# A product of the identity with zeros in TensorE's queue, and side stages placed anew

### Which function is being tuned?

```python
h = tok(x)                                  # mean over 128 hidden channels: (128, 64, 64)
h = concat([cls_tok, h], axis=1)            # 65 tokens for each image
h = h + attn(layernorm(h))
h = h + moe(layernorm(h))                   # 8 experts, the top 2 weighted

# inside attn: after the layernorms, w_in, the convolution and silu give u = xc
dA = delta * A                              # 48 states for each of 128 channels
dB_u = delta * u * Bm
dA_cumsum = exp(reversed cumsum of dA along the tokens)
xs = cumsum(dB_u * dA_cumsum) / (dA_cumsum + 1e-12)
y = einsum('bldn,bln->bld', xs, Cm) + u * D
x = x + (y * silu(res)) @ w_out
# then layernorm, fc1, rfft, complex mixing with Wr and Wi, irfft, fc2
```

### What was edited?

In each step from the fourth on, TensorE issues one more product right after `add_z`: the 128 x 128 identity times a column of zeros (`credit[:, 0:1]`, which is set to 0.0 at the start) read 256 times, added to the first quarter of y. It adds zero, so y is unchanged. There are 45 of them in each of 8 blocks, 360 in all. The turns in the table are new for most side stages; the stages themselves and their waits are the same.

```diff
-EARLY = """yg:1 tail_U:0 tail_A:1 tail_dBu:1 tail_a:4 tail_ax:0 tail_x:0 tail_z:0 tail_y:8 yg_last:7 proj:9 x1:7 hx:6
-    hx_b:15""".split()
+EARLY = """yg:1 tail_U:1 tail_A:2 tail_dBu:2 tail_a:2 tail_ax:1 tail_x:1 tail_z:1 tail_y:8 yg_last:7 proj:10 x1:10
+    hx:10 hx_b:18""".split()
-PRE = """pads:18 turn:13 h_out:16 ln0_c:16 ln0_s:18 ln0_v:19 ln0_r:21 ln0_d:21 ln1_c:22 ln1_s:24 ln1_v:22 ln1_r:24
+PRE = """pads:20 turn:14 h_out:18 ln0_c:19 ln0_s:21 ln0_v:21 ln0_r:21 ln0_d:21 ln1_c:22 ln1_s:23 ln1_v:22 ln1_r:23
...
-LATE = """ln3_c:58 ln3_s:59 ln3_v:60 ln3_r:59 ln3_d:58 f0_a:61 f0_b:64 f0_out:64 dft0:67 dft0_out:70 mix0:70
+LATE = """ln3_c:60 ln3_s:59 ln3_v:62 ln3_r:63 ln3_d:62 f0_a:64 f0_b:67 f0_out:67 dft0:68 dft0_out:68 mix0:69
...
+            def keep_busy(n):
+
+                if n >= 3:
+                    mm(psY4[:, 0, :], w("ident"), credit[:, 0:1].to_broadcast([128, QM]), start=False, stop=False)
+
             def iteration(i, ip, pre, post):
                 pe.wait_ge(s["du_ready"], i * 2 + 2)
                 for n in range(DST):
...
                     side_work_at(3 * n, work, i, ip, pre, post)
                     if n >= 3 or post:
                         add_z(i, n - 3)
+                    keep_busy(n)
                     side_work_at(3 * n + 1, work, i, ip, pre, post)
```

More of the change, by code:

```diff
@@ new lines @@
+PRE = """pads:20 turn:14 h_out:18 ln0_c:19 ln0_s:21 ln0_v:21 ln0_r:21 ln0_d:21 ln1_c:22 ln1_s:23 ln1_v:22 ln1_r:23
+    ln1_d:23 ln1_a:26 ln2_c:30 ln2_s:28 ln2_v:30 ln2_r:28 ln2_d:30 ln2_a:30 res0:31 res0_t:31 res0_g:31
+    res1:36 res1_t:36 res1_g:34 cv0_a:37 cv0_b:41 cv0_t:41 cv0_u:43 cv1_a:43 cv1_b:44 cv1_t:44 cv1_u:44
+    v0:46 v0_abs:47 v1:51 v0_exp:47 v0_rnd:45 v0_err:47 v0_log:47 v0_sum:47 v1_abs:47 bc0:51 v1_exp:47
+    bc0_out:47 bc1:53 v1_rnd:46 v0_du:47 v1_err:47 bc1_out:49 bc_keep:49 v1_log:47 v1_sum:47 dsum:49
+    v1_du:50 d_last:51 d_keep:52""".split()
@@ new lines @@
+LATE = """ln3_c:60 ln3_s:59 ln3_v:62 ln3_r:63 ln3_d:62 f0_a:64 f0_b:67 f0_out:67 dft0:68 dft0_out:68 mix0:69
+    mix0_out:70 fc20:72 fc20_out:73 f1_a:74 f1_b:75 f1_out:76 dft1:75 dft1_out:76 mix1:77 mix1_out:77
+    fc21:84 fc21_out:82 idft:87 hA:82 ln4_c:87 ln4_s:88 ln4_v:88 ln4_r:89 ln4_d:88 hx2:97 logits:93
+    logits_out:91 hid0:94 hid0_out:95 route0:95 hid1:95 hid1_out:95 route1:95 hid2:96 hid2_out:95 route2:95
+    hid3:96 hid3_out:96 route3:95 gelu0:96 pair_exp:96 route4:96 route5:96 comb0:101 comb0_out:98 comb1:102
+    comb1_out:100 pick0:102 gate0:100 pick1:102 gate1:102 pick2:104 gate2:104 pick3:106 gate3:106 acc0_a:109
+    acc0_b:109 fin0:109 hid4:113 hid4_out:114 hid5:113 hid5_out:118 hid6:118 hid6_out:121 hid7:118
+    hid7_out:121 gelu1:121 pick4:123 gate4:122 pick5:127 gate5:127 pick6:129 gate6:130 pick7:136 gate7:138
+    acc1_a:140 acc1_b:140 fin1:141 out_turn:143 out_out:143""".split()
```

### What did one profiled run look like?

The page is one execution under the profiler, slowest core; times in us unless marked ns, Lnnn a source line. Parts: engine busy times, 40 slices in busy tenths (PEclk is TensorE's granted clock), DMA queues, the critical chain, the costliest instruction groups (busy, mean ns, idle before and its releaser), DMA issues.

```text
span 2320.0 us, 32384 instructions
## 1 busy us (share of the span) xinstructions
PE 1647.8 (71%) x11628; PEld 771.8 (33%) x11628; DVE 1749.4 (75%) x1382; ACT 1404.2 (61%) x1767; POOL 1702.0 (73%) x808
## 2 busy tenths in 40 slices
PE   4376777796777777687776778677776866687674
PEld 3142224252433324242342424333342423142251
DVE  1188887788887887888877887888878887888602
ACT  2376556767477665776576764856667674567422
POOL 0289887987888787887779687887779877887600
PEclk7576557777687767876687867866777766577555
DMA  1522542244333332243422342243422342322000
GB/s 64 135 75 81 131 109 56 81 102 102 79 74 91 93 86 78 81 100 95 106 56 81 89 115 80 56 118 83 107 56 85 99 102 61 80 71 72 24 1 5
DMA packets 64413, 189.02 MB, mean 81 GB/s; under 512 B 14064, under 2 KB 22256, under 8 KB 63984
## 3 DMA queue, kind: packets, MB, share of 16 engines
q1 hardware_dynamic: 61040, 175.08, 30.2%
q10 hardware_dynamic: 3200, 11.72, 1.4%
HBM read 172.93 MB, written 13.84 MB: 81 GB/s over the span
## 4 chain that ended last, share of the span: by engine, by line
PE 38%; DVE 28%; ACT 15%; issue 11%; POOL 5%; DMA 1%; DVEq 0%; SPq 0%; ACTq 0%; POOLq 0%
PE ps L994 38%; DVE xs L971 11%; DVE ps L962 8%; ACT a L709 2%; ACT m L718 2%; DVE ps L971 2%; ACT L543 1%; DVE ps L980 1%; POOL wz L501 1%; DVE room L785 1%; DVE m L983 1%; POOL m L508 1%; ACT ln L545 1%; DMA Ct<-bc_scratch 1%; ACT L592 1%
## 5 line engine op out<-in xcount | busy, mean ns | idle before, releaser
L501 POOL TENSOR_TENSOR wz<-xs,Ct 128x1024 f32<-128x1024 f32 x336 | 746.5, 2222 | 347.6 <-DVE xs L971 293.3
L971 DVE TENSOR_TENSOR_SCAN xs<-a,ps 128x1024 f32<-128x1024 f32 x336 | 768.0, 2286 | 73.6 <-ACT a L709 45.6
L508 POOL TENSOR_TENSOR m<-m,wz 128x1024 f32<-128x1024 f32 x336 | 794.3, 2364 | 38.7 <-ACT m L718 9.0
L718 ACT ACTIVATE m<-dsum_t,eps_col,Ahalf 128x1024 f32<-128x1024 f32 x384 | 474.3, 1235 | 434.7 <-PE ps L994 387.4
L962 DVE TENSOR_TENSOR ps<-ps,Bt 128x1024 f32<-128x1024 f32 x384 | 472.0, 1229 | 142.7 <-PE ps L994 96.0
L994 PE MATMUL ps<-du,pack 32*128 32x512 f32 x512 | 379.2, 877 | 119.0 <-DVE ps L962 105.9
L709 ACT ACTIVATE a<-delta_t,Aneg 128x1008 f32<-128x1008 f32 x384 | 431.0, 1122 | 14.6 <-DMA delta_t<-delta_scratch 11.3
L994 PE MATMUL ps<-m,pack 128*32 128x256 f32 x3072 | 316.3, 503 | 67.0 <-POOL m L508 62.3
L994 PE MATMUL ps<-wz,pack 128*32 128x256 f32 x2688 | 287.4, 511 | 67.1 <-POOL wz L501 66.9
L994 PE MATMUL ps<-room,pack 128*32 128x260 f32 (+5 forms) x992 | 214.5, 550 | 70.4 <-DVE room L792 33.3
L994 PEld LDWEIGHTS ps<-du,pack 32*128 32x128 f32 x512 | 118.3, 255 | 292.0 <-DVE ps L962 153.3
(11 more groups left out here) (158 smaller groups left out, 1720.9 us busy)
## 6 DMA issues: line engine op xcount, KB each, us to landing
delta_t<-delta_scratch SPq DMA_DIRECT2D x128, 520.0 KB, 4.6
dsum_t<-dsum_scratch SPq DMA_DIRECT2D x128, 520.0 KB, 6.3
Bt<-bc_scratch SPq DMA_DIRECT2D x24, 520.0 KB, 7.9
Ct<-bc_scratch SPq DMA_DIRECT2D x24, 520.0 KB, 7.8
room<-x_dram SPq DMA_DIRECT2D x16, 512.0 KB, 7.3
delta_scratch<-room ACTq DMA_DIRECT2D x8, 520.0 KB, 3.9
dsum_scratch<-room ACTq DMA_DIRECT2D x8, 520.0 KB, 2.6
bc_scratch<-room ACTq DMA_DIRECT2D x8, 390.0 KB, 3.3
```

Of the source, the lines that this page charges most:

```text
L501: pool.tensor_tensor(img(wz[:, p, :], GRID), img(xs[:, p, :], GRID), head(Ct[:, ip, n % NG, :]), ALU.mult).then_inc(s["w_done"], 1)
L508: pool.tensor_tensor(m[:, n % 3, :], m[:, n % 3, :], wz[:, p, :], ALU.mult)\
L718: act.activation(img(m[:, n % 3, :], GRID), head(dsum_t[:, g % 2, :]), ACT.Tanh, scale=Ahalf[:, n:n + 1], bias=eps_col[:, 3:4]).then_inc(s ...
L971: dve.tensor_tensor_scan(to, a[:, p, :, :].rearrange("p e l -> p (e l)"), flat(psX), 0.0, ALU.mult, ALU.add).then_inc(s["x_done"], 1)
```

### How long did it take before?

| what | before |
|---|---|
| time, median of 3 runs | 2329.55 us (2324.71 to 2332.76) |
| the profiled execution: its own time / its span | 2321.79 us / 2320.0 us |
| TensorE (PE) busy | 1647.8 us (71%) |
| VectorE (DVE) busy | 1749.4 us (75%) |
| GpSimd (POOL) busy | 1702.0 us (73%) |
| ScalarE (ACT) busy | 1404.2 us (61%) |
| granted TensorE clock, mean over the span | 0.707 |

### What was predicted before the run?

TensorE was taken to hold the largest part of the chain of waits, 38%, about 880 us. From 2330 us, plus 100 for products, minus 130 for the clock, minus 15 for pulls and turns: 2285 us, range 2190 to 2390 us.

### Faster or slower?

The edit cost 1.8% of the run time.

The changed kernel takes 2372.48 us (median of 4 runs, 2356.42 to 2381.09) against 2329.68 us for the kernel before (also 4 runs): ratio 1.0178, 95% interval 1.0116 to 1.0239. It is slower by 43 us, where 45 us less was forecast.

What follows compares the result with a forecast made beforehand.

Steps and rivals of the forecast that it cites:

- The new turns and shorter pulls save 15 us: Shorter pulls of du, and side stages moved by new turns to where waits are shorter: 15 us less.
- The clock rises to about 0.83, which takes 130 us off TensorE's part of the chain: On TensorE, full-array products in each step lift the mean clock from 0.71 to 0.83; 880 us shrink to 750.
- The products cost 200 to 370 us of TensorE, about 100 us of it on the chain: 360 added products on TensorE, 0.55 us each at full clock, 1.03 at half; 40% on the chain, about 100 us.
- Cost and gain weighed against each other: The sum for TensorE's chain: 100 us added by products at a 40% share, 130 us off 880 by the clock.
- The way to the other side: Side-stage waits keep TensorE's clock near 0.71; products add 115 us: about 2420 us at worst; slower by over 0.3%: 0.30.
- The products can't fill a wait on a side stage, since the queue is in order: In TensorE's queue, products can't run during waits on side stages, so a clock of 1.00 is not expected.

### Why was the prediction wrong?

The forecast was 45 us less: 100 us of added products on the chain of waits (the chain followed back from the last instruction), 130 us back from the clock, and 15 us from the shorter pulls of `du` and the new turns. Measured was 43 us more. Both steps failed, each with the wrong sign. Products and clock together were put at 30 us less; with the products alone, on the turns of the kernel before, the kernel took 26 us more. The new turns were put at a gain; alone, without products, they cost 18 us.

In the changed kernel the main cause is one stage in one place: `res1`, TensorE's product for the second half of the gate's input, on which a tanh on ScalarE and then a multiplication on VectorE wait. The new turns put it behind the pull of `du` in TensorE's queue. With that one turn put back, products and all other new turns in place, the changed kernel took 2338.16 us instead of 2372.48 us, so 34 of the 43 us hang on it. The same turn moved in the kernel before cost 17 us. In the traces, 26.9 of the 31.7 us by which the first seven blocks differ lie in the six steps around the stage. In the third block the two engines stood idle there for 4.33 and 2.42 us, and the clock fell from 0.91 to 0.50, so that the product took 1.96 us instead of 1.09. VectorE's wait for the stage, 27.3 us over the run instead of 5.4, is a sign of it and no measure: with all new turns and no products this wait was 30.3 us and the loss 18 us, with the middle table's new turns alone 23.3 us and 38 us.

These amounts are not shares of one sum. Taking the products out of the changed kernel gives back 27 us and putting the one stage back 34 us, together more than the 43 us that were lost. Either the two make each other dearer, or the other new turns gain by themselves; the kernel that would tell, with the stage put back and no products, was not run.

Point by point:

- *The new turns and shorter pulls save 15 us.* The prediction said itself that this term rested on no row, and its sign was wrong: the new turns without products cost 18 us, and those of the middle table alone 38 us. The pulls did get shorter in the changed kernel (774 ns a record instead of 877). The kernel's code shows what the move does: in every third step the pull stands first, and turn 36 is the start of such a step. Moving a stage from turn 35 to turn 36 is not one place later but behind a pull of about 2 us, which itself waited 1.27 us for VectorE.
- *The clock rises to about 0.83, which takes 130 us off TensorE's part of the chain.* The direction was right; the size was not. It rose to 0.775. With products alone it was 0.765 and TensorE's other work shrank by 145 us over the whole span, not on the chain alone. With two products in each step the clock did reach 0.827, at the price of 470 us of products, and the kernel was still 0.4% slower than before.
- *The products cost 200 to 370 us of TensorE, about 100 us of it on the chain.* They took 315 us, within the bounds given, at 0.87 us each; 100 us at 40% stands for 250 us, too low, since one product took 0.70 us at full clock and 1.22 us at half where 0.55 and 1.03 us were assumed. About a third of the products, 121 of 360, took over 1 us each.
- *Cost and gain weighed against each other.* The sum counted the cost at 40%, as most of it would fall into idle time, but the clock's gain at full, as if the whole chain of 880 us scaled with the clock. With products alone, 168 us more of net work on TensorE became 30 us of span, and TensorE's part of the chain grew from about 882 to 940 us; the sum had 30 us less for these two terms.
- *The way to the other side*, named as a clock that stays near 0.71, was not what happened. The clock did rise, and the time grew all the same. Its own terms add up to about 2430 us, not 2420, and both lie outside the range that was given. That 2372 us lies inside this range says nothing for the sum, which pointed the other way.
- *The products can't fill a wait on a side stage, since the queue is in order.* This held where it was looked at: behind a 2.89 us wait on a layernorm the clock was at 0.50 again, and the product itself took 1.22 us there.

What is left after the stage is put back, 0.28%, is the sum of the products and the other new turns. On the old turns the products alone cost 26 us, so with the products in place the other new turns are worth some 18 us, by difference. That is near the 15 us that were put at them, but by luck: the term had no row behind it, and the one stage more than undid it.

### What carries over to other kernels?

Work that is added only to raise an engine's clock is paid in full in that engine's queue, and has to be weighed against the clock's gain by the same share of the critical path; add up busy and idle time for both. In a queue that is worked off in order, look at what stands between a stage's old and new place, not at the distance between them: one turn later, behind a pull, was worth 34 of the 43 us here. When a change has a large visible part and a table of small moves, run the two apart before explaining either.

### What did the runs show of the hardware?

- The same products with 32 rows instead of 128 left TensorE busier, 82% of the span against 77%, and its mean granted clock lower, 0.651 against 0.775; without products it was 71% and 0.694. The Trainium skill ("TensorE: Matmul & The Clock Gate", section "What's actually happening") says that the clock is set by how busy the engine has been recently. Between these two runs the busier engine had the lower clock, so the busy share of a profile alone doesn't tell the clock here; a part of that busy share is the low clock itself, at which the same product takes 1.22 us instead of 0.70.
- Half the columns did not halve a product of the full identity: 0.49 us at full clock for 128 columns against 0.70 us for 256.
- More of the added products was better than less, between one and two in each step: 313 and 470 us of them on the old turns took 2353 and 2338 us, at clocks of 0.765 and 0.827. Half-length products, 223 us, took 2359 us, which can't be told from the 2353. A trial of one product doesn't tell what two will do.
